# Local attention: the weighted sums formed turned, the probabilities divided by ScalarE's sums, the query norms within the exponential

## The diff under test

- The weighted sums are formed turned: the values are the stationary operand and the transposed weights the moving one, so the result lies as head dimension by token, and the transposes of it (`b_out_turn`) are gone. ScalarE copies it from `wide[0]`.
- The column of ones is gone. Each exponential gives its row's sum as an accumulator output; VectorE inverts the sums and multiplies the probabilities by them, in two halves, ahead of their transposes.
- VectorE normalises the keys only. The query norms enter as the exponential's per-partition scale and, times the maximum, as its bias. The scores have the opposite sign from before.
- Order: VectorE divides tile k-2 in step k, behind its exponentials and ahead of the squared norms; ScalarE's copy of the turned output moves behind the copies of queries and keys.

```diff
...
 HEADS, DIM, WIN = 8, 64, 64
 INNER = HEADS * DIM
 HP = HEADS // 2
-QK_SCALE = -8.0
+QK_SCALE = 8.0
 KEYS = 2 * WIN
-VCOL = DIM + 1
-MASKED = 1e30
+MASKED = -1e30
 
 HID = CH * 4 * 2 // 3
 HCH = -(-HID // P)
...
         hT = sb("hT", [P, 2, SEQ + 1])
         b_sq = sb("b_sq", [P, 2 * INNER])
         b_ss = sb("b_ss", [P, 2 * HEADS])
-        b_rn = sb("b_rn", [P, 2 * HEADS])
-        b_qk_rot = sb("b_qk_rot", [P, 2 * INNER])
+        b_rn = sb("b_rn", [P, 3, 2 * HEADS])
+        b_kn = sb("b_kn", [P, INNER])
         b_ra = sb("b_ra", [P, 2 * INNER])
         b_rb = sb("b_rb", [P, 2 * INNER])
         b_qT = sb("b_qT", [P, HP, P])
 
         b_kT = sb("b_kT", [P, HP, 2 * UPS, WIN])
 
-        b_v = sb("b_v", [P, UPS, HEADS, VCOL])
-        b_vb = sb("b_vb", [P, UPS, HEADS, VCOL])
+        b_v = sb("b_v", [P, UPS, HEADS, DIM])
+        b_vb = sb("b_vb", [P, UPS, HEADS, DIM])
         b_mx = sb("b_mx", [P, HEADS])
         b_p = sb("b_p", [P, HEADS, KEYS])
         b_pT = sb("b_pT", [P, HEADS, P])
+        b_bias = sb("b_bias", [P, HEADS])
+        b_sum = sb("b_sum", [P, HEADS])
         b_rs = sb("b_rs", [P, HEADS])
-        b_o = sb("b_o", [P, HEADS, DIM])
         b_oT = sb("b_oT", [P, HP, P])
 
         c_w1 = sb("c_w1", [P, 2, HCH * P])
...
                 def head_norms(i):
                     m = l * STEPS_B + i
                     pool.wait_ge(b_ss_ready, m + 1)
-                    if m:
-                        pool.wait_ge(rot_ready, m)
-                    inverse_norm(b_rn[:], b_ss[:]).then_inc(b_rn_ready, 1)
+                    if m >= 3:
+                        pool.wait_ge(p_exp, 2 * (m - 2))
+                    inverse_norm(b_rn[:, m % 3], b_ss[:]).then_inc(b_rn_ready, 1)
                     pool.drain()
 
                 def b_step(k):
...
                     if m:
                         act.wait_ge(vb_sb, 32 * m)
                     each = bank[0][:].rearrange("p (h d) -> p h d", h=HEADS)
-                    copy(b_v[:, i % UPS, :, 0:DIM], each).then_inc(v_sb, 1)
+                    copy(b_v[:, i % UPS], each).then_inc(v_sb, 1)
 
                 def b_queries(i):
                     act.wait_ge(qT_ps, l * STEPS_B + i + 1)
...
 
                 def b_exp(i, half):
 
+                    m = l * STEPS_B + i
                     if half == 0:
-                        act.wait_ge(mx_ready, l * STEPS_B + i + 1)
+                        act.wait_ge(mx_ready, m + 1)
+                        if m:
+                            act.wait_ge(pT_ps, 2 * m)
                     for h in range(half * HP, (half + 1) * HP):
+                        head = 2 * (h % HP) + h // HP
                         last = nc.scalar.activation(b_p[:, h], wide[2][:, h * KEYS:(h + 1) * KEYS], ACT.Exp,
-                                                    bias=b_mx[:, h:h + 1], scale=-1.0)
+                                                    bias=b_bias[:, h:h + 1], scale=b_rn[:, m % 3, head:head + 1],
+                                                    accum_out=b_sum[:, h:h + 1])
                     last.then_inc(p_exp, 1)
 
                 def b_weights_turned(i, half):
...
                     copy(b_pT[:, half * HP:(half + 1) * HP], where.rearrange("p (h t) -> p h t", t=P)).then_inc(pT_sb, 1)
 
                 def b_out_turned(i):
-                    act.wait_ge(oT_ps, l * STEPS_B + i + 1)
-                    copy(b_oT[:], bank[0][:].rearrange("p (k t) -> p k t", t=P)).then_inc(oT_sb, 1)
+                    m = l * STEPS_B + i
+                    act.wait_ge(o_ps, m + 1)
+                    if m:
+                        act.wait_ge(wo_ps, m)
+                    copy(b_oT[:], wide[0][:, 0:512].rearrange("p (k t) -> p k t", t=P)).then_inc(oT_sb, 1)
 
                 def b_step(k):
                     if k < TILES:
                         b_shifted(k)
                     if 0 <= k - 3 < TILES:
                         b_weights_turned(k - 3, 1)
-                    if 0 <= k - 4 < TILES:
-                        b_out_turned(k - 4)
                     if k < TILES:
                         b_squares_q(k)
                     if 0 <= k - 2 < TILES:
...
                         b_values(k - 1)
                         b_keys(k - 1)
                         b_queries(k - 1)
+                    if 0 <= k - 3 < TILES:
+                        b_out_turned(k - 3)
                     if 0 <= k - 2 < TILES:
                         b_weights_turned(k - 2, 0)
 
...
                 b_weights_turned(i, 1)
                 act.wait_ge(ffn_w_loaded, (l + 1) * (FFN_LOADS * 16))
                 c_affine(m1)
-                b_out_turned(i - 1)
                 nc.scalar.activation(act_none[:], ident[:, 0:1], ACT.Gelu)
+                b_out_turned(i)
                 c_gelus(m1)
-                b_out_turned(i)
                 c_affine(m1 + 1)
                 for b in range(BATCH - 3):
                     c_step(m1 + b, 3)
...
             V.memset(zeros[:], 0.0).then_inc(zeros_ready, 1)
             for pad in (c_w1[:, :, HID:HCH * P], c_w2[:, HCH - 1], c_b1[:], hT[:, :, 0:1], b_kT[:, :, 1::UPS, :]):
                 V.memset(pad, 0.0).then_inc(zeroed, 1)
-            for ones in (b_v[:, 1], b_v[:, 0, :, DIM:VCOL]):
-                V.memset(ones, 1.0).then_inc(zeroed, 1)
+            V.memset(b_v[:, 1], 0.0).then_inc(zeroed, 1)
 
             dve.wait_ge(x_loaded[0], 16)
             x_stats(0)
...
                 def b_cosine(i, a):
                     m, at = l * STEPS_B + i, l * UPS + i % UPS
                     if a == 0 and m:
-                        dve.wait_ge(rot_ready, m)
+                        dve.wait_ge(qT_ps, m)
                     here = slice(a * INNER, (a + 1) * INNER)
                     mult(b_ra[:, here].rearrange(heads, d=DIM), wide[1][:, here].rearrange(heads, d=DIM),
                          t_cos[:, at, a].unsqueeze(1).broadcast_to([P, HEADS, DIM])).then_inc(k_rot if a else q_rot, 1)
...
                     m = l * STEPS_B + i
                     dve.wait_ge(rot_sum, m + 1)
                     dve.wait_ge(b_rn_ready, m + 1)
-                    if m:
-                        dve.wait_ge(qT_ps, m)
-                    mult(b_qk_rot[:].rearrange(heads, d=DIM), b_ra[:].rearrange(heads, d=DIM),
-                         b_rn[:].unsqueeze(2).broadcast_to([P, 2 * HEADS, DIM])).then_inc(rot_ready, 1)
+                    mult(b_kn[:].rearrange(heads, d=DIM), b_ra[:, INNER:2 * INNER].rearrange(heads, d=DIM),
+                         b_rn[:, m % 3, HEADS:2 * HEADS].unsqueeze(2).broadcast_to([P, HEADS, DIM])).then_inc(rot_ready, 1)
 
                 def b_maximum(i):
                     m = l * STEPS_B + i
...
                     if m:
                         dve.wait_ge(p_exp, 2 * m)
                     V.tensor_reduce(out=b_mx[:], in_=wide[2][:].rearrange("p (h j) -> p h j", j=KEYS),
-                                    axis=AXX, op=ALU.min).then_inc(mx_ready, 1)
-
-                o_v = wide[0][:].rearrange("p (g c) -> p g c", c=512)[:, :, 0:4 * VCOL].rearrange(
-                    "p g (h d) -> p g h d", d=VCOL)
-                rs = b_rs[:].rearrange("p (g h) -> p g h", g=2).unsqueeze(3)
-
-                def b_sums_inverted(i):
-                    dve.wait_ge(o_ps, l * STEPS_B + i + 1)
-                    V.reciprocal(rs, o_v[:, :, :, DIM:VCOL]).then_inc(rs_ready, 1)
-
-                def b_weighted(i):
-                    m = l * STEPS_B + i
-                    dve.wait_ge(rs_ready, m + 1)
-                    if m:
-                        dve.wait_ge(oT_ps, m)
-                    mult(b_o[:].rearrange("p (g h) d -> p g h d", g=2), o_v[:, :, :, 0:DIM],
-                         rs.broadcast_to([P, 2, HEADS // 2, DIM])).then_inc(o_ready, 1)
+                                    axis=AXX, op=ALU.max).then_inc(mx_found, 1)
+                    dve.wait_ge(mx_found, m + 1)
+                    V.scalar_tensor_tensor(out=b_bias[:].rearrange("p (r k) -> p r k", r=2),
+                                           in0=b_mx[:].rearrange("p (r k) -> p r k", r=2), scalar=-1.0,
+                                           in1=b_rn[:, m % 3, 0:HEADS].rearrange("p (k r) -> p r k", r=2),
+                                           op0=ALU.mult, op1=ALU.mult).then_inc(mx_ready, 1)
+
+                def b_sums_inverted(i, half):
+                    m, here = l * STEPS_B + i, slice(half * HP, (half + 1) * HP)
+                    dve.wait_ge(p_exp, 2 * m + half + 1)
+                    V.reciprocal(b_rs[:, here], b_sum[:, here]).then_inc(rs_ready, 1)
+
+                def b_weights(i, half):
+                    m, here = l * STEPS_B + i, slice(half * HP, (half + 1) * HP)
+                    dve.wait_ge(rs_ready, 2 * m + half + 1)
+                    mult(b_p[:, here], b_p[:, here],
+                         b_rs[:, here].unsqueeze(2).broadcast_to([P, HP, KEYS])).then_inc(p_normed, 1)
 
                 def b_added(i):
                     dve.wait_ge(wo_ps, l * STEPS_B + i + 1)
```

(68 more changed lines are left out.)

## The computation

```python
def local_attention(q, k, v):                      # 8 heads of 64, windows of 64, 8 x 256 tokens
    bq = q.reshape(b, h, w, WINDOW, d) * QK_SCALE  # QK_SCALE = 8
    bk, bv = look_around(bk), look_around(bv)      # the window before and the own one: 128 keys
    sim = jnp.einsum('bhwid,bhwjd->bhwij', bq, bk)
    sim = jnp.where(mask, -jnp.finfo(sim.dtype).max, sim)
    attn = jax.nn.softmax(sim, axis=-1)
    out = jnp.einsum('bhwij,bhwjd->bhwid', attn, bv)
    return out.reshape(b, h, n, d)

def _layer(x, wqkv, qs, ksc, wo, ...):
    q, k, v = jnp.split(shift_token(x) @ wqkv, 3, axis=-1)
    q, k = l2norm(q) * qs, l2norm(k) * ksc
    q, k = rotary_xpos(q, k)
    x = x + local_attention(q, k, v) @ wo
    ...                                            # feed-forward
```

## The kernel as it stood

| what | value |
|---|---|
| median of 3 runs | 544.45 us (544.08 to 544.88) |
| profiled execution, its own time | 543.99 us |
| its span | 542.2 us |
| granted TensorE clock, mean | 0.978 |
| busy, TensorE / VectorE / ScalarE / GpSimd | 500.0 / 448.9 / 333.2 / 251.5 us |

### Its profile

How to read it: one execution, slowest core, us unless ns; L and a number is a source line. 1 busy time by engine, 2 the same in 40 slices (tenths; PEclk the granted TensorE clock), 3 DMA queues, 4 the chain that set the end, 5 groups by cost and what they waited for, 6 DMA issues and landing times.

```text
span 542.2 us, 13793 instructions
## 1 busy us (share of the span) xinstructions
PE 500.0 (92%) x5324; PEld 356.9 (66%) x5324; DVE 448.9 (83%) x945; ACT 333.2 (61%) x765; POOL 251.5 (46%) x222
## 2 busy tenths in 40 slices
PE   8799999999984799999999999968999999999983
PEld 3356666666652467777777789836677776778873
DVE  6667778978677999999999866489999999986766
ACT  4355545455542588788887754348788887876330
POOL 4587697769234244243342333143342442432455
PEclk9799999999997899999999999989999999999998
DMA  5400000000000011121121210001121321220002
GB/s 169 131 1 2 2 2 1 3 1 2 1 1 1 20 42 41 25 47 31 39 45 26 47 64 24 1 20 42 22 45 25 89 44 25 47 44 11 3 17 62
DMA packets 21837, 17.19 MB, mean 32 GB/s; under 512 B 9698, under 2 KB 17292, under 8 KB 21772
## 3 DMA queue, kind: packets, MB, share of 16 engines
q1 hardware_dynamic: 21772, 16.31, 12.4%
HBM read 5.69 MB, written 1.05 MB: 12 GB/s over the span
## 4 chain that ended last, share of the span: by engine, by line
PE 47%; issue 19%; POOLq 17%; POOL 8%; DVE 6%; ACT 2%; DMA 1%; SPq 0%; DVEq 0%
POOLq L465 15%; PE wide L1418 10%; PE bank L1528 5%; PE wide L1507 5%; PE wide L1477 4%; PE wide L1444 4%; PE bank L1418 4%; PE wide L1563 4%; PE bank L1518 2%; PE wide L1495 2%; PE bank L1495 2%; POOLq L459 2%; PE wide L1573 2%; POOL rstd L460 2%; PE wide L1463 2%
## 5 line engine op out<-in xcount | busy, mean ns | idle before, releaser
L464 POOL TENSOR_TENSOR b_rn<-b_ss,power 128x16 f32<-128x16 f32 x32 | 94.1, 2941 | 157.0 <-DVE b_ss L1061 156.9
L464 POOL TENSOR_TENSOR a_rn<-a_ss,power 128x64 f32<-128x64 f32 x7 | 73.9, 10552 | 20.7 <-DVE a_ss L880 20.7
L1418 PE MATMUL wide<-b_wqkv,hT 128*128 128x512 f32 x128 | 70.6, 643 | 9.8 <-DVE b_ra L812 9.1
L721 ACT ACTIVATE b_p<-wide,b_mx 128x128 f32<-128x128 f32 x256 | 69.3, 389 | 5.7 <-DVE b_mx L1084 5.7
L617 ACT ACTIVATE a_exp<-wide,feat_bias 128x1024 f32<-128x1024 f32 x32 | 35.6, 1113 | 29.8 <-PE wide L1267 29.6
L1290 PE MATMUL wide<-a_f 64*128 64x128 f32 x768 | 52.6, 285 | 0.0
L1290 PEld LDWEIGHTS wide<-a_f 64*128 64x128 f32 x768 | 46.7, 192 | 6.7 <-issue 5.5
L1061 DVE TENSOR_REDUCE b_ss<-b_sq 128x16 f32<-128x1024 f32 x32 | 39.0, 1218 | 12.4 <-ACT b_sq L696 12.4
L1563 PE MATMUL wide<-c_hT,c_w 128*128 128x256 f32 x192 | 46.4, 379 | 0.0
L1507 PEld LDWEIGHTS wide<-b_vb,b_pT 128*64 128x64 f32 x512 | 32.4, 137 | 20.7 <-issue 17.7
L812 DVE TENSOR_TENSOR a_S<-wide,causal 128x1024 f32<-128x1024 f32 x32 | 39.1, 1222 | 8.3 <-PE wide L1290 7.9
(11 more groups left out here) (158 smaller groups left out, 1136.8 us busy)
## 6 DMA issues: line engine op xcount, KB each, us to landing
b_vb<-b_v SPq DMA_DIRECT2D x64, 130.0 KB, 2.4
b_wqkv<-L_ffn_wqkv SPq DMA_DIRECT2D x2, 768.0 KB, 5.1
result<-xn SPq DMA_DIRECT2D x8, 128.0 KB, 1.8
xs<-xs SPq DMA_DIRECT2D x32, 31.8 KB
c_w<-L_ffn_w SPq DMA_DIRECT2D x4, 170.5 KB
x<-L_attn_x SPq DMA_DIRECT2D x1, 512.0 KB, 5.8
b_wo<-L_ffn_wo SPq DMA_DIRECT2D x2, 256.0 KB, 6.1
x<-L_attn_x SPq DMA_DIRECT2D x2, 128.0 KB, 2.3
```

The source lines that it names most:

```text
L464: G.tensor_tensor(out, x, power[:, 0:1].broadcast_to(list(out.shape)), ALU.pow)
L721: last = nc.scalar.activation(b_p[:, h], wide[2][:, h * KEYS:(h + 1) * KEYS], ACT.Exp, bias=b_mx[:, h:h + 1], scale=-1.0)
L1418: return T.matmul(out, hT[:, i // UPS % 2, at:at + P], b_wqkv[:, a * INNER:(a + 1) * INNER], start=True, stop=True)
```

## On the chip

New time over old: 1.1076, so slower.

| | before | after |
|---|---|---|
| median | 544.79 us (544.08 to 545.16) | 602.85 us (601.28 to 603.88) |
| ratio | | 1.1076, 95% interval 1.1051 to 1.1101 |
| span of the profiled execution | 542.2 us | 599.4 us |

A forecast was written before the change was run, and what follows sets the result against it. It took a loop through VectorE to bound the attention step: 6.8 us plus 3.8 to 4.6 us of exponentials, likeliest near 10.5 us. Two microseconds more in some 30 steps, about 61 us, gave 605 us, range 575 to 635 us.

The forecast's parts named there:

- The loop through VectorE: Attention step: second reciprocal waits for all eight exponentials, with squared norms, sines, cosines and next maximum behind; step near 10.5 us.
- VectorE's own work: VectorE in each attention step: work removed and added nets about 0.5 us more, level with the old step.
- The loop's length: Attention step's loop through VectorE: 6.8 us plus exponentials of 3.8 to 4.6 us; likeliest step near 10.5 us.
- The price of the scale: ScalarE's exponentials: a scale read per partition adds 0.10 us to each, making eight take 3.0 us.
- The price of the sum: ScalarE's exponentials: the accumulated sum adds an estimated 0.1 to 0.2 us to each, making eight take 3.8 to 4.6 us.
- TensorE's saved transposes: TensorE in attention: 0.44 us less in each of 32 tiles, 14 us at most, disappearing in its new waits.
- case for the other side: Attention: scale and sum ride free, VectorE's work fits its gaps, TensorE keeps its 14 us: 531 us; faster 0.04.
- The count of steps: Attention stage: two microseconds more in some 30 steps, about 61 us in all.

## Afterwards

### Why the prediction was right, and where its parts were off

**The main cause.** The change made eight exponentials 1.46 us longer (3.63 us instead of 2.17) and placed VectorE's second reciprocal and the two multiplies of the probabilities between them and the next tile's work, in a loop without slack. Nearly all of the 30 attention steps grew by the same 1.46 us, from 8.45 to 9.91 us, and the kernel from 544.79 to 602.85 us. With the accumulated sums left out, eight exponentials were 0.73 us shorter, the step 0.73 us shorter and the kernel 26 us faster (576.89 us). With the per-partition scale left out as well it took 556.08 us. So the longer exponentials carry 47 of the 58 us in the new order.

**The loop through VectorE: right.** The prediction said that the second reciprocal waits for all exponentials while squared norms, sines, cosines and the next maximum stand behind it. The trace shows that wait (1.41 us a step) and back-to-back work behind it. Moving one multiply and the queries' sines into the wait, with no work removed, gave a step of 9.30 us and 583.18 us.

**VectorE's own work: right.** The forecast was about 0.5 us more a step, level with the old step. VectorE was busy for 8.02 us of an 8.45 us step before, and for 8.36 us of a 9.91 us step after. Its work alone would not have made the step longer; the wait in it did.

**The loop's length: 0.6 us too long.** The forecast was 6.8 us for everything in the loop but the exponentials, and 3.8 to 4.6 us for those. These add up to 10.6 to 11.4 us; the 10.5 us that it named as likeliest lies below both. Measured: 4.97 us from the squared norms' start to the first exponential (269.88 to 274.85), 3.66 us to the second reciprocal, 1.28 us to the next squared norms, 9.91 us in all. So the exponentials were 0.1 to 0.9 us shorter than forecast, and the rest was 6.25 us instead of 6.8. That first term was taken from the old step: 5.21 us from the squared norms to the first exponential, plus 0.2 us for the bias. But that stretch held waits, on the scores and on ScalarE's squares of the queries. The kernel before, VectorE and ScalarE:

```profile
275.81 1.23 DVE L1084 TENSOR_REDUCE b_mx<-wide 128x8 f32<-128x1024 f32 x1
...
276.83 0.60 ACT L692 ACTIVATE b_sq<-wide 128x512 f32<-128x512 f32 x1 [0.59 <-PE wide L1418]
```

The maximum started 3.70 us behind the squared norms (272.11 us); it is 3.52 us after the change (269.88 to 273.40), over the same instructions. The first exponential (277.32 us) stood right behind squares that had waited for TensorE; after the change it waits for the bias alone. A stretch between two starts is not a duration.

**The price of the scale: right.** The forecast was 0.10 us each, from two rows of other functions. With the sums left out, an exponential with the scale is 468 ns against 390 ns before, and the next starts 0.35 instead of 0.25 us later. The Trainium skill, "ScalarE: Activation LUTs", section "What ACT_TABLE_LOAD costs", states about 93 ns for each operand that is read per partition; the trace agrees by the distance of starts (0.73 us over eight is 91 ns), while the row itself grew by 78 ns.

**The price of the sum: just under the estimate.** The forecast was 0.1 to 0.2 us each. It is an instruction of its own, 211 ns in its row, which overlaps its neighbours, so that only 0.09 us a head is added (0.73 us over eight).

**TensorE's saved transposes: right that they buy nothing.** 0.44 us a tile went from TensorE's queue, 14 us over 32 tiles. But that time had covered ScalarE's copies. The new copy of the weighted sums, `b_oT`, stands on ScalarE behind those of keys and queries, and the kernel's semaphores let TensorE write the next input over the sums in PSUM only behind it. With exponentials as short as before, TensorE waits 0.50 us for it and the step is 8.71 us, 0.26 us longer than before the change. The prediction's case for the other side was that scale and sum ride free and TensorE keeps its 14 us, 531 us in all. With both costs of the exponentials left out, the kernel was still 25 us above that.

**The count of steps: the missing part that hid the error.** 30 steps times 2.05 us gave 61 us. Measured were 30 times 1.46, 43.8 us. The other 13.4 us lie at the layers' edges, for which the forecast had no term: 5.2 us in the first and last steps, 5.2 us between the layers, 3.9 us at the end, less 0.8 us at the start. That the total was hit within 2.2 us is luck: a step that was forecast 0.6 us too long (18 us over 30 steps) nearly cancelled the missing edges. With the middle of its own terms, 11.0 us a step, the same sum would have given about 621 us.

**Is it the length or the order?** Each costs alone, and more together. Long exponentials in the old kernel cost 0.60 us a step (9.05 us; 572.03 us). The new order and its extra work with short exponentials cost 0.26 us a step (8.71 us; 556.08 us). Together they cost 1.46 us, more than the sum of 0.86. The rows suggest why: alone, each is partly absorbed by waits (0.86 of the 1.46 us in the old order) that the other removes.

### What to carry to other kernels

When an instruction of a pipelined step grows, find the next consumer that blocks in order behind it: if an engine's in-order queue ties that consumer to the next tile's work and nothing in that loop waits for anything else, the whole growth is paid once a step, however idle the growing engine looks on average (ScalarE was 61% busy). Where the loop still holds other waits, they absorb a part first, as 0.86 of 1.46 us in the old order. A sum that rides on eight small activations is paid eight times; price it by the distance of starts. And work taken off the busiest engine is worth only what is left when the copies that it had covered lie bare.

### What the hardware showed beyond the forecast

At the end of layer 0 the changed kernel leaves TensorE idle for 3.63 us, while the last tile's exponentials run and VectorE inverts their sums and multiplies the first half of the probabilities. TensorE's timeline there, and ScalarE's first gelu behind it:

```profile
337.34 1.12 PE L1498 MATMUL wide<-ident,b_p 128*128 128x128 f32 x4 [3.63 <-DVE b_p L819]
```

```profile
345.11 1.20 ACT L769 ACTIVATE c_gelu<-wide,c_b 128x256 f32<-128x256 f32 x3 [0.64 <-PE wide L1554]
```

The same transposes in the kernel before, behind a last maximum at 308.43 us:

```profile
310.88 0.66 PE L1495 MATMUL wide<-ident,b_p 128*128 128x128 f32 x4 [0.36 <-ACT b_p L721]
```

And the changed kernel in windows of 2 us (length; busy us of TensorE's matmuls, its weight loads, VectorE, ScalarE and GpSimd, each with its instructions; granted clock, DMA share, GB/s):

```profile
337.00:339.00 2.00, 1.66 (x8) 1.66 (x9) 1.93 (x9) 0.51 (x1) 0.00 (x0) 0.50 0.03 7
...
341.00:343.00 2.00, 2.00 (x25) 1.88 (x22) 0.00 (x0) 0.90 (x2) 0.08 (x1) 0.50 0.03 8
...
345.00:347.00 2.00, 2.00 (x15) 1.84 (x14) 0.71 (x5) 1.66 (x4) 1.30 (x3) 1.00 0.07 15
```

The granted clock is 0.50, the lower of the two levels (1.2 GHz), from 337 to 343 us, and 1.00 again from 345 us. The same four transposes of the probabilities, 1.12 us there, took 0.60 us in the steps ahead. In the kernel before, TensorE was busy for 7.68 of the 8.30 us between the last maximum and the first gelu, and the clock stayed at 1.00. The Trainium skill, "TensorE: Matmul & The Clock Gate", section "What's actually happening", says that the throttled clock is the default and activity releases it; this trace agrees, with 0.50 behind the idle time and 1.00 again from 345 us, after TensorE had worked nearly without a pause since 337.34 us.

From the last maximum to the first gelu it took 13.7 us (331.40 to 345.11) instead of 8.3 us (308.43 to 316.69). The slow clock is the smaller part of these 5.4 us. The first transposes of the probabilities start 5.94 us behind the last maximum instead of 2.45 us, so 3.49 us are waiting ahead of them: all eight exponentials end 1.7 us later, and the transposes now stand behind them and VectorE's division, where before the first half of the exponentials was enough. Only 1.96 us are left for the stretch from the transposes to the gelu, in which the clock was low. How much of these the clock alone costs was not tried.
